# Tiles 28 and 29 by DMA transpose, tile 30's projection in one piece, the last four LoRA parts together

## Chip, cores, metric

One core of one Trainium2 chip. The metric is the device time of one execution in microseconds (us), as a median of the runs shown.

## What is computed

The input x has 128 samples of 32 channels x 512 values, so 4096 rows of 512. A small network on `cond_128` gives each sample a 32 x 32 mixing matrix and a bias per channel. The mixed rows go through a dense layer and a mixture of eight LoRA experts whose weights are the sparsemax of a router, and the result is added to x:

```python
h = gelu(cond @ W0 + b0); h = gelu(h @ W1 + b1)
att = softmax(h @ W2 + b2)
agg_w = einsum('bk,koi->boi', att, weight[..., 0]); agg_b = att @ bias_k
y = einsum('boi,bih->boh', agg_w, x) + agg_b[:, :, None]
base = einsum('bsd,od->bso', y, W_base) + b_base
weights = sparsemax(einsum('bsd,ed->bse', y, W_router) + b_router)
hh = einsum('bsd,edr->bser', y, lora_A)
out = x + base + einsum('bser,bse,ero->bso', hh, weights, lora_B)
```

## The kernel before

The 4096 rows are 32 tiles (0 to 31) of 128 rows. Every large product is made of three matmuls on values split into a high and a low part (high x high, high x low, low x high).

For a tile t the steps are these. `mix(t)` (TensorE, L622): eight matmuls that apply the mixing matrix and leave the transposed result in PSUM. `hi_y(t)` (ScalarE, L319) and `lo_y(t)` (VectorE, L478) split it into y_hi and y_lo. `project(t, first, last)` (TensorE, L628): 24 matmuls of 324 columns, which give the dense part, the 128 LoRA products and the 8 router values in two halves of a PSUM buffer; there are three such buffers (`BUFS`), tile t uses buffer t mod 3. `route(t)` (VectorE, L492): eight short instructions, sparsemax of the router values and its product with the LoRA values, written to `g`. Then g has to be transposed, and split into gT_hi and gT_lo (`lo_gT`, L487). `lora_out(t)` (TensorE, L650): six matmuls of 256 columns that add the experts' outputs to the dense part. `finish(t)` (VectorE, L517): adds PSUM to the residual in `xs`, which frees the buffer. SyncE stores the tile (L221).

The transposed g comes in one of two ways. For the tiles in `BY_DMA`, 1 to 27, ScalarE copies g into two planes of 16 bits (`part_g`, L337) and issues a DMA transpose; one tile later it joins the planes and makes gT_hi (`join_g`, L345). For the others TensorE transposes it (`transpose_g`, L639) and ScalarE makes gT_hi from PSUM (`hi_gT`, L333). For the tiles in `LATE`, 0 to 27, the LoRA output is computed two tiles later, at matmul 18 of tile t + 2; tile 28's stands at matmul 20 of tile 29.

GpSimd adds to `xs` the bias of the mixing step, scaled by ScalarE (`scale_csum`, L327, into `ab_row`), and then `b_base` (`residual`, L264). ScalarE's queue for a tile t is: hi_y(t+2), join_g(t-1), part_g(t), scale_csum(t+1). VectorE's is: route(t), lo_y(t+2), lo_gT(t-1), finish(t-1). All queues run in program order; semaphores join them.

At the end the order is written out by hand (L693 to L727). Tile 31 is projected in two column bands, the middle one with the router and LoRA columns first (`project_last(MID)`) and then the outer one. TensorE's order before is: half of tile 30, transpose of tile 29, middle band of tile 31, rest of tile 30, lora_out(29), transpose(31), seven outer matmuls, transpose(30), three outer matmuls, the band's LoRA part, two outer matmuls, the outer LoRA part, tile 30's LoRA in two halves. VectorE adds each of these four parts to the residual (L558, L560, L564) and SyncE and ScalarE store them.

Of the kernel before, what the change touches and what calls it, by code (L numbers as in the profile page):

```python
# [19 lines left out]
def adaln_ffn_program(nc: bass.Bass, x, cond, wk, proj, b_row, lora_b, consts, out):  # L20
    TOK, D = x.shape
    TILES = TOK // P
    C = D // P
# [7 lines left out]
    HALF = (proj.shape[1] // C - P) // 2  # L31
# [6 lines left out]
    EARLY = 8  # L38
    AHEAD = 6
    LAST = TILES - 1  # L40
    FIRST_TRANSPOSE_AT, TRANSPOSE_AT, LORA_AT, LATE_LORA_AT = 16, 12, 20, 18

    LATE = range(TILES - 4)


    BY_DMA = range(1, TILES - 4)
    SMALL = HALF - BH
    QUARTER = HALF // 2
    SIDE = QUARTER - SMALL
# [3 lines left out]
    with ctx:  # L53
# [46 lines left out]
        gT = sb("gT", [P, 2, P])  # L100
# [22 lines left out]
        def ps_out(t):  # L123
            b = 2 * (t % BUFS)
            return ps_o_all[:, b:b + 2, :]
# [9 lines left out]
        def ps_small(t):  # L135
            b = 2 * (t % BUFS) * 512 + HALF
            return ps_o_flat[:, b:b + 2 * (512 - HALF)].rearrange("p (h n) -> p h n", h=2)[:, :, 0:SMALL]

        def ps_gT(t):
            return ps_out(t)[:, 1, HALF:HALF + P]  # L140
# [7 lines left out]
        def route_scratch(bank, first):  # L148
            return [bank[:, first + n * E:first + (n + 1) * E] for n in range(5)]


        ps_mid_last, ps_outer_last = ps_out(LAST)[:, 0, 0:HALF], ps_out(LAST)[:, 1, 0:HALF]
# [3 lines left out]
        ps_gT_last = ps_y_all[:, LAST % 2, 256:256 + P]  # L156
# [161 lines left out]
        def _(act):  # L318
# [14 lines left out]
            def hi_gT(t, ps, count):  # L333
                act.wait_ge(gT_mm, count if t < BY_DMA[0] else count - len(BY_DMA))
                nc.scalar.copy(gT_hi[:, t % 2, :], ps).then_inc(gT_hi_done, 1)

            def part_g(t):  # L337

                p, n = t % 2, t - BY_DMA[0] + 1
                act.wait_ge(g_done, t + 1)  # L340
                nc.scalar.copy(g_parts[:, p, :, :], g[:, p, :].bitcast(U16).rearrange("p (n h) -> p h n", h=2)).then_inc(parted, 1)  # L341
                act.wait_ge(parted, n)
                act.dma_start_transpose(gT_parts[:, p, :, :], g_parts[:, p, :, :].rearrange("p h n -> p (h n)")).then_inc(gT_in, 16)
# [53 lines left out]
            for t in range(1, LAST - 1):  # L397
                hi_y(t + 2)
                if t - 1 in BY_DMA:
                    join_g(t - 1)  # L400
                if t in BY_DMA:
                    part_g(t)
                scale_csum(t + 1)
                if t not in BY_DMA:
                    hi_gT(t, ps_gT(t), t + 1)
                if t <= 4:
                    for j, s in quadrants[2 * t - 2:2 * t]:
                        cp = late_mix(nc.scalar.copy, j, s)
                    if t == 4:
                        cp.then_inc(mixm_act, 1)  # L410
            scale_csum(LAST)
            hi_gT(LAST, ps_gT_last, LAST)
            hi_gT(LAST - 1, ps_gT(LAST - 1), TILES)

            row = out_t[LAST].rearrange("p (h n) -> p h n", h=2)
            xs_last = xs[:, LAST:TILES + 1, :].rearrange("p t d -> p (t d)")
# [6 lines left out]
        def _(dve):  # L423
# [63 lines left out]
            def lo_gT(t, ps, count):  # L487
                dve.wait_ge(gT_hi_done, count)
                nc.vector.tensor_tensor(gT_lo[:, t % 2, :], ps, gT_hi[:, t % 2, :].bitcast(F32),
                                        ALU.subtract).then_inc(gT_lo_done, 1)  # L490
# [26 lines left out]
            def finish(t):  # L517
                dve.wait_ge(x_sum_done, t + 1)
                dve.wait_ge(out_mm, t + 1)
                nc.vector.tensor_tensor(xs[:, t, :].rearrange("p (h n) -> p h n", h=2), ps_base(t),  # L520
                                        xs[:, t, :].rearrange("p (h n) -> p h n", h=2), ALU.add).then_inc(out_done, 1)

            for t in range(LAST - 1):
                if t in (0, EARLY):
                    dve.wait_ge(zb_done, 1 if t == 0 else 2)
                route(t, ps_small(t), route_scratch(ps_out(t)[:, 0, :], HALF + SMALL), t + 1)
                lo_y(t + 2)
                if t - 1 in BY_DMA:
                    lo_gT(t - 1, gT[:, (t - 1) % 2, :], t)
                if t == 0:  # L530
                    late = slice(P // 2, P)
                    nc.vector.tensor_copy(agg_late[late], ps_agg[late, :, SPT * EARLY:]).then_inc(agg_dve, 1)
                    lo_gT(0, ps_gT(0), 1)
                    dve.wait_ge(lb_hi_done, 1)
                    nc.vector.tensor_tensor(lb_lo[:, 0:D], lb_raw[:, :], lb_hi[:, 0:D].bitcast(F32),
                                            ALU.subtract).then_inc(lb_lo_done, 1)
                    dve.wait_ge(mixm_zeroed, 2)
                    dve.wait_ge(agg_dve, 1)
                elif t not in BY_DMA:
                    lo_gT(t, ps_gT(t), t + 1)  # L540
                elif t <= 4:
                    for j, s in quadrants[2 * t - 2:2 * t]:
                        cp = late_mix(nc.vector.tensor_copy, j, s)
                    if t == 4:
                        cp.then_inc(mixm_dve, 1)
                if t - 1 in LATE:
                    finish(t - 1)
                if t not in LATE and t < LAST - 2:
                    finish(t)
            route(LAST, ps_small_last, route_scratch(ps_scratch_last, HALF), LAST)  # L550
            route(LAST - 1, ps_small(LAST - 1), route_scratch(ps_out(LAST - 1)[:, 0, :], HALF + SMALL), TILES)
            lo_gT(LAST, ps_gT_last, LAST)
            finish(LAST - 2)
            lo_gT(LAST - 1, ps_gT(LAST - 1), TILES)
            xs_last = xs[:, LAST:TILES + 1, :].rearrange("p t d -> p (t d)")
            dve.wait_ge(x_sum_done, TILES)
            dve.wait_ge(mid_mm, 1)
# [9 lines left out]
        def _(pe):  # L567
# [71 lines left out]
            def transpose_g(t, ps, count, start=False):  # L639
                pe.wait_ge(g_done, count)  # L640
                nc.tensor.matmul(ps, g[:, t % 2, :], ident, is_transpose=True, start=start, stop=True,  # L641
                                 skip_group_check=True).then_inc(gT_mm, 1)
# [7 lines left out]
            def lora_out(t):  # L650
                pe.wait_ge(gT_lo_done, t + 1)
                lora_half(t, 0)
                lora_half(t, 1).then_inc(out_mm, 1)
# [11 lines left out]
            for t in range(1, LAST - 1):  # L665
                pe.wait_ge(y_lo_done, t)
                if t == 1:
                    pe.wait_ge(csum_small_done, 1)
                    pe.wait_ge(csum_base_done, 1)
                if t == 2:  # L670
                    pe.wait_ge(agg_act, 1)
                    pe.wait_ge(agg_dve, 1)
                if t >= BUFS:
                    pe.wait_ge(out_done, t - BUFS + 1)
                at = FIRST_TRANSPOSE_AT if t == 1 else TRANSPOSE_AT
                project(t, 0, at)
                if t - 1 not in BY_DMA:
                    transpose_g(t - 1, ps_gT(t - 1), t)
                project(t, at, LATE_LORA_AT)
                if t == 2:  # L680
                    pe.wait_ge(lb_lo_done, 1)
                if t - 2 in LATE:
                    lora_out(t - 2)
                project(t, LATE_LORA_AT, LORA_AT)
                if t - 1 not in LATE:
                    lora_out(t - 1)
                project(t, LORA_AT, 6 * C).then_inc(proj_mm, 1)
                if t + 2 == EARLY:
                    pe.wait_ge(mixm_act, 2)
                    pe.wait_ge(mixm_dve, 2)  # L690
                mix(t + 2)

            pe.wait_ge(y_lo_done, LAST - 1)  # L693
            pe.wait_ge(out_done, LAST - BUFS)
            project(LAST - 1, 0, 3 * C)
            transpose_g(LAST - 2, ps_gT(LAST - 2), LAST - 1)

            def project_last(cols, ps, first, last):
                for m in range(first, last):
# [12 lines left out]
            pe.wait_ge(y_lo_done, LAST)  # L712
            pe.wait_ge(out_done, LAST - BUFS + 1)
            project_last(MID, ps_mid_last, 0, 3 * C).then_inc(proj_mm, 1)
            project(LAST - 1, 3 * C, 6 * C).then_inc(proj_mm, 1)
            lora_out(LAST - 2)
            transpose_g(LAST, ps_gT_last, LAST, start=True)
            project_last(OUTER, ps_outer_last, 0, 7)
            transpose_g(LAST - 1, ps_gT(LAST - 1), TILES)
            project_last(OUTER, ps_outer_last, 7, 10)  # L720
            pe.wait_ge(gT_lo_done, LAST)
            lora_last(ps_mid_base, mid).then_inc(mid_mm, 1)
            project_last(OUTER, ps_outer_last, 10, 3 * C)
            lora_last(ps_outer_base, outer).then_inc(outer_mm, 1)
            pe.wait_ge(gT_lo_done, TILES)
            for h in range(2):
                lora_half(LAST - 1, h).then_inc(half_mm, 1)  # L727

# [48 lines left out]
```

## Time and profile before

| | us |
|---|---|
| median of 3 runs | 180.84 (180.48 to 181.16) |
| the profiled execution | 180.53 |
| its span | 178.6 |
| TensorE matmul busy | 174.6 (98%) |
| VectorE busy | 109.9 (62%) |
| GpSimd busy | 96.9 (54%) |
| ScalarE busy | 84.1 (47%) |

The span runs from the first to the last instruction. What lies around it in the profiled execution is 180.53 - 178.6 = 1.9 us. Matmuls are pipelined, one begins before the last has ended, so the busy time of TensorE is no measure of its work; the chain of work that ended last counts each matmul only with what it adds.

### The profile page before, as it was taken

To read this page: it belongs to the slowest core of one execution; us is meant where nothing else is said; L and a number is where in the kernel's file an instruction comes from. 1 tells how busy PE (TensorE), PEld (TensorE's weight loads), DVE (VectorE), ACT (ScalarE), POOL (GpSimd) and SP (SyncE) were. 2 spreads that over 40 slices of the span, in tenths; PEclk is the share of its full clock that TensorE was granted. 3 is DMA by queue.
4 is the path that set the end of the run, shared out by engine and by line. 5 is a ranking of instruction groups with operands and counts; after the bars stand their busy time and mean duration, and the time that the engine had idled before them with its cause. 6 is when DMAs were issued, how large, how long until landed. Compare 5 with 4: busy or idle time off the path is not lost.

```text
span 178.6 us, 3421 instructions
## 1 busy us (share of the span) xinstructions
PE 174.6 (98%) x1244; PEld 169.8 (95%) x1244; DVE 109.9 (62%) x387; ACT 84.1 (47%) x181; POOL 96.9 (54%) x85
## 2 busy tenths in 40 slices
PE   8999999999999999999999999999999999999993
PEld 5569999999999999999999999999999999999992
DVE  0785997675666555566655555665555566655583
ACT  4778366666454335534533454454345535433410
POOL 8279995435555444455544445555444455546460
PEclk9999999999999999999999999999999999999999
DMA  5992023344334224443433344343234534220205
GB/s 188 343 354 106 4 82 113 86 138 132 117 133 124 85 83 127 132 126 125 124 89 100 101 136 132 117 132 111 94 80 135 133 118 134 73 77 10 108 4 176
DMA packets 18704, 21.36 MB, mean 120 GB/s; under 512 B 8992, under 2 KB 9888, under 8 KB 18688
## 3 DMA queue, kind: packets, MB, share of 16 engines
q1 hardware_dynamic: 10624, 19.16, 32.7%
q10 hardware_dynamic: 8064, 1.99, 5.3%
q8 instruction: 10, 0.16, 0.5%
q14 instruction: 6, 0.05, 0.1%
HBM read 10.98 MB, written 8.39 MB: 108 GB/s over the span
## 4 chain that ended last, share of the span: by engine, by line
PE 96%; DVE 2%; DVEq 0%; issue 0%
PE ps_o L635 60%; PE ps_y L620 15%; PE ps_o L646 12%; PE ps_o L702 2%; PE ps_o L579 2%; PE ps_o L573 2%; PE ps_o L660 1%; PE ps_o L616 1%; PE ps_o L708 0%; DVE wk_terms L441 0%; PE ps_y L589 0%; DVE xs L560 0%; PE ps_o L641 0%; PE ps_y L586 0%; DVE wk_signed L439 0%; PE ps_o L602 0%
## 5 line engine op out<-in xcount | busy, mean ns | idle before, releaser
L271 POOL TENSOR_TENSOR xs<-xs,ab_row 128x512 f32<-128x512 f32 x32 | 41.5, 1296 | 66.1 <-ACT ab_row L330 66.0
L635 PE MATMUL ps_o<-proj_hi,y_hi 128*128 128x324 f32 x240 | 57.7, 322 | 0.0
L635 PE MATMUL ps_o<-proj_hi,y_lo 128*128 128x324 f32 x240 | 55.3, 311 | 0.0
L635 PE MATMUL ps_o<-proj_lo,y_hi 128*128 128x324 f32 x240 | 55.1, 311 | 0.0
L520 DVE TENSOR_TENSOR xs<-ps_o,xs 128x512 f32<-128x512 f32 x30 | 20.7, 691 | 46.1 <-PE ps_o L646 46.0
L274 POOL TENSOR_TENSOR xs<-xs,b_base 128x512 f32<-128x512 f32 x32 | 41.7, 1304 | 4.6
L635 PEld LDWEIGHTS ps_o<-proj_hi,y_lo 128*128 128x128 f32 x240 | 40.5, 188 | 0.0
L635 PEld LDWEIGHTS ps_o<-proj_lo,y_hi 128*128 128x128 f32 x240 | 40.3, 188 | 0.0
L330 ACT ACTIVATE ab_row<-csum,abias 128x512 f32<-128x512 f32 x32 | 23.2, 726 | 34.4 <-issue 34.3
L635 PEld LDWEIGHTS ps_o<-proj_hi,y_hi 128*128 128x128 f32 x240 | 38.4, 189 | 0.0
L321 ACT CAST y_hi<-ps_y 128x512 fp32r<-128x512 f32 x31 | 18.2, 587 | 42.1 <-PE ps_y L620 42.1
L620 PE MATMUL ps_y<-mixm,xs 128*128 128x128 f32 x248 | 32.6, 274 | 0.0
L620 PEld LDWEIGHTS ps_y<-mixm,xs 128*128 128x128 f32 x248 | 31.3, 191 | 0.3 <-issue 0.2
L480 DVE TENSOR_TENSOR y_lo<-ps_y,y_hi 128x512 fp32r<-128x512 f32 x31 | 21.4, 691 | 0.8 <-ACT y_hi L321 0.8
L646 PE MATMUL ps_o<-lb_hi,gT_lo 128*128 128x256 f32 x62 | 17.4, 280 | 0.0
L646 PE MATMUL ps_o<-lb_hi,gT_hi 128*128 128x256 f32 x62 | 17.3, 279 | 0.0
L646 PE MATMUL ps_o<-lb_lo,gT_hi 128*128 128x256 f32 x62 | 17.3, 279 | 0.0
L348 ACT COPY gT<-gT_parts 128x256 uint16<-128x256 uint16 x27 | 13.2, 490 | 0.0
L646 PEld LDWEIGHTS ps_o<-lb_hi,gT_hi 128*128 128x128 f32 x62 | 11.6, 188 | 0.0
L646 PEld LDWEIGHTS ps_o<-lb_hi,gT_lo 128*128 128x128 f32 x62 | 11.6, 188 | 0.0
L646 PEld LDWEIGHTS ps_o<-lb_lo,gT_hi 128*128 128x128 f32 x62 | 11.6, 188 | 0.0
L341 ACT COPY g_parts<-g 128x256 uint16<-128x256 uint16 x27 | 10.8, 401 | 1.1 <-DVE g L513 1.1
(99 smaller groups left out, 159.3 us busy)
## 6 DMA issues: line engine op xcount, KB each, us to landing
xs<-x_in_dram SPq DMA_DIRECT2D x32, 256.0 KB, 3.0
out_dram<-xs SPq DMA_DIRECT2D x30, 256.0 KB, 2.0
proj_raw<-proj_dram SPq DMA_DIRECT2D x4, 388.0 KB, 5.1
gT_parts<-g_parts ACTq DMA_TRANSPOSE x27, 2.3
lb_raw<-lora_b_dram SPq DMA_DIRECT2D x1, 256.0 KB, 6.5
b_base<-b_row_dram SPq DMA_DIRECT2D x1, 256.0 KB, 7.0
cond_sb<-cond_dram SPq DMA_DIRECT2D x1, 206.0 KB, 2.4
wk_raw<-wk_dram SPq DMA_DIRECT2D x1, 192.0 KB, 4.4
```

The costliest lines, as they stand in the source:

```text
L271: nc.gpsimd.tensor_tensor(xs[:, t, :], xs[:, t, :], ab_row[:, t % 2, :], ALU.add).then_inc(x_ab_done, 1)
L274: nc.gpsimd.tensor_tensor(xs[:, t, :], xs[:, t, :], b_base[:, :], ALU.add).then_inc(x_sum_done, 1)
L321: nc.scalar.copy(y_hi[:, t % 2, :, :], ps_y(t % 2)).then_inc(y_hi_done, 1)
L330: nc.scalar.activation(ab_row[:, t % 2, :].rearrange("p (h n) -> p h n", h=2), csum_base, ACT.Copy, scale=abias[:, t, :]).then_inc(ab_row_ ...
L341: nc.scalar.copy(g_parts[:, p, :, :], g[:, p, :].bitcast(U16).rearrange("p (n h) -> p h n", h=2)).then_inc(parted, 1)
L348: nc.scalar.copy(gT[:, p, :].bitcast(U16).rearrange("p (n h) -> p h n", h=2), gT_parts[:, p, :, :]).then_inc(joined, 1)
L480: nc.vector.tensor_tensor(y_lo[:, t % 2, :, :], ps_y(t % 2), y_hi[:, t % 2, :, :].bitcast(F32), ALU.subtract).then_inc(y_lo_done, 1)
L520: nc.vector.tensor_tensor(xs[:, t, :].rearrange("p (h n) -> p h n", h=2), ps_base(t), xs[:, t, :].rearrange("p (h n) -> p h n", h=2), ALU. ...
L573: nc.tensor.matmul(ps_warm, one.broadcast_to([P, P]), one.broadcast_to([P, 2 * P]), start=True, stop=True)
L620: return nc.tensor.matmul(ps[:, c, :], xs[:, t, c * P:(c + 1) * P], mixm[:, t, :], start=True, stop=True)
L635: mm = nc.tensor.matmul(ps_half(t, h), a[:, t % 2, c, :], b[:, c, h, :], start=(m < 2), stop=(m >= 6 * C - 2), skip_group_check=True)
L646: mm = nc.tensor.matmul(ps_base(t)[:, h], a[:, t % 2, :], b[:, h * BH:(h + 1) * BH], start=False, stop=(n == 2), skip_group_check=True)
```

## The change

`LATE` becomes tiles 0 to 29 and `BY_DMA` tiles 1 to 29. So tiles 28 and 29 go through ScalarE and a DMA transpose, and their LoRA output stands at matmul 18 of the tile two on, where that is written in the loop (tile 27's) or by hand (tile 28's, in tile 30; tile 29's behind the middle band). Tile 30 is projected in one piece and ahead of tile 31's middle band, and route(30) comes ahead of route(31). The transposes of tiles 30 and 31 change places, and the outer band is projected to its end before one wait for both gT_lo; then the four LoRA parts follow each other.

```diff
-    FIRST_TRANSPOSE_AT, TRANSPOSE_AT, LORA_AT, LATE_LORA_AT = 16, 12, 20, 18
+    FIRST_TRANSPOSE_AT, TRANSPOSE_AT, LATE_LORA_AT = 16, 12, 18
-    LATE = range(TILES - 4)
+    LATE = range(TILES - 2)
-    BY_DMA = range(1, TILES - 4)
+    BY_DMA = range(1, TILES - 2)
...
-                if t in BY_DMA:
-                    part_g(t)
+                part_g(t)
                 scale_csum(t + 1)
-                if t not in BY_DMA:
-                    hi_gT(t, ps_gT(t), t + 1)
...
             scale_csum(LAST)
-            hi_gT(LAST, ps_gT_last, LAST)
-            hi_gT(LAST - 1, ps_gT(LAST - 1), TILES)
+            join_g(LAST - 2)
+            hi_gT(LAST - 1, ps_gT(LAST - 1), LAST)
+            hi_gT(LAST, ps_gT_last, TILES)
...
-                elif t not in BY_DMA:
-                    lo_gT(t, ps_gT(t), t + 1)
...
-                if t not in LATE and t < LAST - 2:
-                    finish(t)
-            route(LAST, ps_small_last, route_scratch(ps_scratch_last, HALF), LAST)
-            route(LAST - 1, ps_small(LAST - 1), route_scratch(ps_out(LAST - 1)[:, 0, :], HALF + SMALL), TILES)
-            lo_gT(LAST, ps_gT_last, LAST)
+            route(LAST - 1, ps_small(LAST - 1), route_scratch(ps_out(LAST - 1)[:, 0, :], HALF + SMALL), LAST)
+            lo_gT(LAST - 2, gT[:, LAST % 2, :], LAST - 1)
+            dve.wait_ge(parted, len(BY_DMA))
+            route(LAST, ps_small_last, route_scratch(ps_scratch_last, HALF), TILES)
+            lo_gT(LAST - 1, ps_gT(LAST - 1), LAST)
+            lo_gT(LAST, ps_gT_last, TILES)
             finish(LAST - 2)
-            lo_gT(LAST - 1, ps_gT(LAST - 1), TILES)
...
-                if t - 1 not in BY_DMA:
-                    transpose_g(t - 1, ps_gT(t - 1), t)
+                if t == 1:
+                    transpose_g(0, ps_gT(0), 1)
...
-                project(t, LATE_LORA_AT, LORA_AT)
-                if t - 1 not in LATE:
-                    lora_out(t - 1)
-                project(t, LORA_AT, 6 * C).then_inc(proj_mm, 1)
+                project(t, LATE_LORA_AT, 6 * C).then_inc(proj_mm, 1)
...
-            project(LAST - 1, 0, 3 * C)
-            transpose_g(LAST - 2, ps_gT(LAST - 2), LAST - 1)
+            project(LAST - 1, 0, LATE_LORA_AT)
+            lora_out(LAST - 3)
+            project(LAST - 1, LATE_LORA_AT, 6 * C).then_inc(proj_mm, 1)
...
             project_last(MID, ps_mid_last, 0, 3 * C).then_inc(proj_mm, 1)
-            project(LAST - 1, 3 * C, 6 * C).then_inc(proj_mm, 1)
             lora_out(LAST - 2)
-            transpose_g(LAST, ps_gT_last, LAST, start=True)
+            transpose_g(LAST - 1, ps_gT(LAST - 1), LAST)
             project_last(OUTER, ps_outer_last, 0, 7)
-            transpose_g(LAST - 1, ps_gT(LAST - 1), TILES)
-            project_last(OUTER, ps_outer_last, 7, 10)
-            pe.wait_ge(gT_lo_done, LAST)
+            transpose_g(LAST, ps_gT_last, TILES, start=True)
+            project_last(OUTER, ps_outer_last, 7, 3 * C)
+            pe.wait_ge(gT_lo_done, TILES)
             lora_last(ps_mid_base, mid).then_inc(mid_mm, 1)
-            project_last(OUTER, ps_outer_last, 10, 3 * C)
             lora_last(ps_outer_base, outer).then_inc(outer_mm, 1)
-            pe.wait_ge(gT_lo_done, TILES)
```

## Rows read from the trace of the kernel before

**Rows 1.** The page: the chain that ended last, shares by engine.

```profile
PE 96%; DVE 2%; DVEq 0%; issue 0%
```

**Rows 2.** Chain in order of time, one steady tile: start us, us, what.

```profile
154.83 2.68 PE ps_o L635 x18
157.51 0.71 PE ps_o L646 x6
158.22 0.89 PE ps_o L635 x6
159.11 0.89 PE ps_y L620 x8
```

**Rows 3.** The same chain, the end of the kernel.

```profile
161.78 0.11 PE ps_o L641
...
171.44 0.70 PE ps_o L646 x6
...
172.25 1.05 PE ps_o L702 x7
173.31 0.14 PE ps_o L641
...
173.89 0.31 PE ps_o L708 x3
...
174.53 0.47 PE ps_o L708 x3
```

**Rows 4.** Timeline of VectorE: start us, us, engine, line, op, out<-in.

```profile
158.33 0.69 DVE L520 TENSOR_TENSOR xs<-ps_o,xs 128x512 f32<-128x512 f32 x1 [1.83 <-PE ps_o L646]
...
171.48 0.17 DVE L497 TENSOR_TENSOR ps_o<-ps_o,zb 128x8 f32<-128x8 f32 x1 [0.20 <-PE ps_o L635]
...
172.77 0.29 DVE L513 TENSOR_TENSOR g<-hb,ps_o 128x128 f32<-128x128 f32 x1
172.98 0.28 DVE L489 TENSOR_TENSOR gT_lo<-ps_y,gT_hi 128x128 fp32r<-128x128 f32 x1
173.18 0.68 DVE L520 TENSOR_TENSOR xs<-ps_o,xs 128x512 f32<-128x512 f32 x1
173.78 0.29 DVE L489 TENSOR_TENSOR gT_lo<-ps_o,gT_hi 128x128 fp32r<-128x128 f32 x1
174.31 0.35 DVE L558 TENSOR_TENSOR xs<-ps_o,xs 128x188 f32<-128x188 f32 x1 [0.24 <-PE ps_o L708]
```

**Rows 5.** Chain in order of time: a matmul that waited for VectorE.

```profile
8.63 0.04 issue
8.67 0.31 PE ps_y L598
```

**Rows 6.** Timeline of ScalarE and its queue, one steady tile.

```profile
156.51 1.19 ACTq L343 DMA_TRANSPOSE gT_parts<-g_parts  x1
157.74 0.73 ACT L330 ACTIVATE ab_row<-csum,abias 128x512 f32<-128x512 f32 x1 [1.26 <-issue]
...
160.52 0.49 ACT L348 COPY gT<-gT_parts 128x256 uint16<-128x256 uint16 x1
161.04 0.30 ACT L350 CAST gT_hi<-gT 128x128 fp32r<-128x128 f32 x1
```

**Rows 7.** Line 343 from 120 to 160 us: the DMA transposes' landing.

```profile
DMA to landing us min/median/max: 2.3/2.3/3.8
```

**Rows 8.** Timeline of GpSimd, one steady tile.

```profile
158.61 1.28 POOL L271 TENSOR_TENSOR xs<-xs,ab_row 128x512 f32<-128x512 f32 x1 [2.44 <-ACT ab_row L330]
160.03 1.30 POOL L274 TENSOR_TENSOR xs<-xs,b_base 128x512 f32<-128x512 f32 x1
```

**Rows 9.** Windows: us, then busy by engine; at the end PEclk, DMA share, GB/s.

```profile
174.60:175.00 0.40, 0.40 (x5) 0.40 (x4) 0.06 (x1) 0.00 (x0) 0.00 (x0) 1.00 0.71 271
...
175.80:176.20 0.40, 0.00 (x0) 0.00 (x0) 0.39 (x2) 0.00 (x0) 0.00 (x0) 1.00 0.15 43
```

**Rows 10.** Line 221, all 30 full stores: landing.

```profile
DMA to landing us min/median/max: 2.0/2.0/4.5
```

## The prediction

> **What bounds the kernel now.** I read the page's chain of work that ended last first, then that chain in order of time, then the timeline of each engine at the end. The chain is 96% TensorE [rows 1], so the kernel is one long queue of matmuls, and an edit pays only if it shortens that queue or the few steps of VectorE and of the stores behind it. A tile of the steady part costs 2.68 + 0.71 + 0.89 + 0.89 = 5.17 us: 18 projection matmuls, the six of the LoRA output of the tile two back, the last 6 projections, and the mix of the tile two ahead [rows 2]. A projection matmul is thus worth 0.149 us. I take the end of tile 30's mix, 159.11 + 0.89 = 160.00, as the last common point: up to there both kernels run the same instructions. From 160.00 to the end of the last LoRA group of tile 31 at 174.53 + 0.47 = 175.00 the kernel of before spends 15.00 us, all on TensorE [rows 3]. The additions and stores behind 175.00 keep their order and shapes.
>
> **What is removed from TensorE.** Two transposes of g (tiles 28 and 29), 0.11 us each on the chain [rows 3]: -0.22. The outer projections of tile 31 are no longer cut by the middle band's LoRA part: before, from 173.45 to 175.00, 1.55 us; uncut, 5 projections at 0.149, 0.31 and 0.47 make 1.52: -0.03. The transpose that comes after the seventh outer projection cost 0.14 where an undisturbed one costs 0.11, since g came just late: -0.03 if g is in time. Sum of the removals: -0.28.
>
> **First new wait: the middle band of tile 31 behind tile 28's addition.** Before, lora_out(28) ran inside tile 29, and the addition that frees the PSUM buffer for tile 31 was long done. Now lora_out(28) stands at matmul 18 of tile 30. In times of this profile: mix(31) ends at 160.00 + 5.17 = 165.17, 18 projections of tile 30 at 167.85, lora_out(28) at 168.56, tile 30 at 169.45. VectorE starts such an addition 0.11 after the LoRA group ends (158.22 to 158.33) and takes 0.69 [rows 2, 4], so it is done at 169.36. The resumed matmul then ends 0.04 + 0.31 later, as the one resumed at 8.67 did [rows 5], at 169.71, where it would have ended at 169.60: +0.11. No row shows this wait itself. Its bounds are 0, if the restart hides behind the last matmul, and 0.25, if the restart pays a whole matmul (0.31) less the 0.06 by which the next one would have been ahead anyway; I take +0.13, near the resumed row. Everything queued behind it on TensorE moves with it.
>
> **Second new wait: lora_out(29) behind the DMA path.** Tile 29's g now goes through ScalarE's copy, a DMA transpose, two more ScalarE steps and VectorE. The steps keep their steady places two periods (10.34 us) later: the DMA is issued at 156.51 + 10.34 = 166.85, and lands 2.3 us later by the median of its kind [rows 6, 7], at 169.15. ScalarE is then in two ab_row steps (the first at 157.74 + 10.34 = 168.08, 0.73 each), to about 169.5; the join takes 0.49 and 0.30 [rows 6], so gT_hi(29) is there at 170.3. But lo_gT(29) stands on VectorE behind route(30), and this is the late term. A route starts 0.04 after its projections end (171.44 to 171.48), its g starts 1.29 after that, and the next instruction 0.21 after g starts [rows 3, 4]. Route(30) starts at 169.49, lo_gT(29) runs 170.99 to 171.28, and the resumed matmul ends at 171.28 + 0.04 + 0.28 = 171.60. The middle band ends at 169.45 + 0.13 + 12 x 0.149 = 171.37, and a flowing matmul would end at 171.49: +0.11, with bounds 0 and 0.25 as above.
>
> **Third new wait: the four LoRA parts behind gT_lo(31).** Lora_out(29) ends at 171.37 + 0.11 + 0.71 = 172.19, transpose(30) at 172.30, seven outer projections at 173.35. Route(31) runs from 171.41 to 172.99, so its g is in time, and transpose(31) ends at 173.46. Before, gT_lo was ready at 173.78 + 0.29 = 174.07, 0.62 after such a transpose ended at 173.45 [rows 3, 4]; now at 174.08. Five outer projections end at 173.46 + 0.74 = 174.20, and the band's first LoRA matmul would end at 174.30; waiting it ends at 174.08 + 0.04 + 0.27 = 174.39. I take +0.10, bounds 0 and 0.25. In the kernel of before this wait was covered, because the other tile's transpose came first.
>
> **The other engines.** VectorE: finish(29) now stands behind both lo_gT, from 174.00 to 174.69. The band's addition, 0.35 long, follows at 174.72 (the LoRA part ends at 174.61 and the addition starts 0.11 later, as 174.31 followed 174.20) [rows 3, 4]. It ends at 175.07, in front of the outer addition at about 175.11. So VectorE doesn't bind, but it gives a floor: without any stall of TensorE the outer addition could still not start before about 175.04, where it starts at 175.03 now. GpSimd: ab_row(29) and ab_row(30) now each stand behind a part_g, so residual(30) and residual(31) keep the steady phase. The steady additions at 158.61 and 160.03 [rows 8] become 168.95 and 170.37 for tile 30, and 171.67 and 173.09 for tile 31, done at 174.39. The band's addition waits for that at 174.72: 0.33 us of cover. ScalarE has idle time for the rest. The GPSIMD Engine Reference of the Trainium skill (Specifications) says that GpSimd shares SBUF interfaces with VectorE and contends with instructions that have two SBUF inputs. Of the moved work that is lo_gT(29), 0.29 us, beside residual(30): by that rule tile 31's sum comes at 174.68 instead of 174.39, which leaves the forecast as it is but takes most of the cover. No row of the steady part shows the two side by side.
>
> **The stores.** Tile 29's 256 KB are stored 0.82 later, as finish(29) moves from 173.18 to 174.00 [rows 4]. Its bytes ran from about 174.6, in a slice of 271 GB/s at 0.71 busy, which is 382 at full, and before the last four stores there was a nearly idle slice (0.15 busy) [rows 9]. From 175.45 tile 29 and the band (350 KB, 0.94 us at 382 GB/s) run to about 176.4 at best, and the last four stores want the engines from about 176.4. Bounds 0 and 0.25 us; I take +0.07. The Trainium skill, DMA: Bandwidth & Descriptors (Issuing engines are not separate DMA queues), says that DMAs of all issuing engines end on the same 16 engines and interleave: by it the overlap is shared by the last stores, and the price is the one above; were they apart, it would be nothing and the sum 0.07 less.
>
> **Sum.** -0.28 + 0.13 + 0.11 + 0.10 = +0.06 on TensorE (the walk above, 174.20 + 0.10 + 0.31 + 0.47 = 175.08, gives +0.08), and +0.07 in the stores: +0.15 us. The profiled execution took 180.53 us; so 180.68. The median of the runs shown is 0.31 above it, at 180.84, and the forecast on that footing is 180.99, in short 181.0.
>
> **Rivals.** *The stalls vanish* (restarts cost little, g is early): TensorE gains up to 0.28, but VectorE's order holds the end at +0.01, and without the store term the time is 180.85. For it speaks that each wait misses by only some 0.1 us; against it the resumed matmul in the rows. *Tile 29's transpose lands late.* It is now on a path with little time: the join must end by 170.99, and ScalarE needs 0.82 for it (160.52 to 161.34) [rows 6], so the DMA has until 170.17, 3.3 after its issue; from there each microsecond is a microsecond of TensorE. The slowest of its kind took 3.8 [rows 7], which gives 0.5 more, 181.5; a landing like the slowest store's 4.5 [rows 10] gives 1.2 more, 182.2. Against it: no load is left by then, and tile 27's store, issued at 164.2 (its LoRA group ends at 163.37, the addition 0.80 later) with the 2.0 of a store's median, has landed at 166.2, while the next one waits for 169.36. *GpSimd binds*: its sum of tile 31 is late by more than 0.33, for instance by 1 us; then the last additions start 0.7 later, 181.7. Against it: its two additions have had the same length throughout.
>
> **How the numbers follow.** Forecast 0.62, stalls vanish 0.22, late transpose 0.10 (about half of it beyond 0.9 us), GpSimd 0.04, something unseen 0.02. With all waits at their lower bound the change is worth -0.28 on TensorE, which VectorE holds to 0.0; with all at their upper bound it is -0.28 + 0.75 + 0.25 = +0.72. That is 180.8 to 181.6 on the footing of the median, and the three runs shown lie up to 0.36 from theirs, which is added below and 0.1 above, where the transpose at 3.8 is taken in too. The range is 180.5 to 181.7. The measurement can tell about 0.5%, 0.9 us, from no change: faster 0.03, same 0.88, slower 0.09.
>
> **What would show it.** In the changed trace, the chain should have no transpose for tiles 28 and 29, three short pauses (before the middle band, before lora_out(29), before the first LoRA part of tile 31) of about 0.1 us each, and an outer addition that starts near 175.1. A pause before lora_out(29) above 0.3 means the DMA; a band addition that waits for the GpSimd sum means that rival; an end more than 3.6 us behind the start of the outer addition means the stores. A change of more than 0.9 us either way would make the whole account wrong.

## The result and the profile after

The changed kernel takes 181.78 us in the median (181.60 to 181.92, 6 runs), the kernel before 180.75 (180.48 to 181.16, 6 runs). The ratio is 1.0064, with a 95% interval of 1.0047 to 1.0081: 1.03 us slower, where 0.15 was forecast and the range ended at 181.7. The profiled execution took 181.92 us.

The page of the changed kernel, its first lines and the chain's shares, which answer to the 96% of [rows 1]:

```profile
span 180.1 us, 3424 instructions
PE 175.1 (97%) x1242; PEld 169.0 (94%) x1242; DVE 110.4 (61%) x387; ACT 85.8 (48%) x185; POOL 96.8 (54%) x85
...
PE 92%; DMA 3%; DVE 2%; SPq 1%; issue 0%; DVEq 0%
```

The 3% of DMA are the first loads. They differ from one execution to the next: tile 30's mix ends at 160.00 in the profile of before, at 160.38 here, and at 159.56 in another execution of this same kernel below. Up to there nothing is changed but this start, so I read every kernel in two stretches: **A**, from the end of tile 30's mix to the start of the addition of tile 31's outer band, and **B**, from there to the end of the span (the span is given to 0.1 us, so B is good to 0.05 by its reading alone). Before, A is 15.03 and B 3.57. Here they are 15.92 and 3.80, together 1.12 more.

The chain of the changed kernel in order of time (start us, us, what), which answers to [rows 3]:

```profile
160.38 2.68 PE ps_o L631 x18
163.07 0.71 PE ps_o L642 x6
...
165.55 2.68 PE ps_o L631 x18
168.23 0.71 PE ps_o L642 x6
168.94 0.90 PE ps_o L631 x6
169.84 0.02 issue
...
171.16 0.29 DVE g L511
171.45 0.77 DVE gT_lo L487
172.22 0.04 issue
172.26 0.98 PE ps_o L642 x6
173.24 0.11 PE ps_o L637
173.35 1.06 PE ps_o L696 x7
174.41 0.11 PE ps_y L637
174.52 0.75 PE ps_o L696 x5
175.27 1.00 PE ps_o L702 x6
176.27 0.02 issue
176.30 0.50 DVE xs L556
```

The tiles up to 169.84 stand where the prediction put them (169.45 there, 0.38 for the later start of this execution). Then the chain leaves TensorE: it runs through route(30) and one lo_gT, which is on it with 0.77 us. The timeline of VectorE and, in the second fence, of GpSimd show that instruction and what stood beside it:

```profile
171.37 0.84 DVE L487 TENSOR_TENSOR gT_lo<-gT,gT_hi 128x128 fp32r<-128x128 f32 x1
172.13 0.16 DVE L495 TENSOR_TENSOR ps_o<-ps_o,zb 128x8 f32<-128x8 f32 x1
...
173.69 0.29 DVE L487 TENSOR_TENSOR gT_lo<-ps_o,gT_hi 128x128 fp32r<-128x128 f32 x1
```

```profile
170.77 1.29 POOL L274 TENSOR_TENSOR xs<-xs,b_base 128x512 f32<-128x512 f32 x1
172.02 1.33 POOL L271 TENSOR_TENSOR xs<-xs,ab_row 128x512 f32<-128x512 f32 x1
```

lo_gT(29) takes 0.84 where the median of its kind is 0.29, and ends at 172.21, 0.15 after GpSimd's addition to tile 30 ends at 172.06. The lo_gT with one input in PSUM takes 0.29 though GpSimd is adding then too. The kernel before had one such case, which I passed over because I read the median (view of line 489 of the kernel before; then its rows on VectorE and GpSimd):

```profile
L489 DVE TENSOR_TENSOR gT_lo<-gT,gT_hi x27: 291/293/669, 27.2 to 161.4; 128x128 fp32r<-128x128 f32 x27
```

```profile
27.16 0.67 DVE L489 TENSOR_TENSOR gT_lo<-gT,gT_hi 128x128 fp32r<-128x128 f32 x1
```

```profile
26.38 1.30 POOL L274 TENSOR_TENSOR xs<-xs,b_base 128x512 f32<-128x512 f32 x1
```

It ends at 27.83, again 0.15 after GpSimd's addition, which ends at 27.68.

### The profile page after: what moved, and what is told of

Its sections match the earlier page's. It is cut to its first block, busy times and chain, and to the rows that moved or that the text cites. A ratio compares the mean times of both kernels' runs of the same rounds, so it can differ in the third digit from the quotient of the medians.

```text
span 180.1 us, 3424 instructions
## 1 busy us (share of the span) xinstructions
PE 175.1 (97%) x1242; PEld 169.0 (94%) x1242; DVE 110.4 (61%) x387; ACT 85.8 (48%) x185; POOL 96.8 (54%) x85
## 4 chain that ended last, share of the span: by engine, by line
PE 92%; DMA 3%; DVE 2%; SPq 1%; issue 0%; DVEq 0%
PE ps_o L631 59%; PE ps_y L616 15%; PE ps_o L642 12%; DMA proj_raw<-proj_dram 3%; PE ps_o L575 1%; PE ps_o L696 1%; PE ps_o L612 1%; PE ps_o L656 1%; PE ps_o L702 1%; SPq L226 0%; DVE gT_lo L487 0%; DVE xs L556 0%; SPq L232 0%; SPq L230 0%; SPq L228 0%
## 5 line engine op out<-in xcount | busy, mean ns | idle before, releaser
L348 ACT COPY gT<-gT_parts 128x256 uint16<-128x256 uint16 x29 | 14.2, 491 | 0.0
L341 ACT COPY g_parts<-g 128x256 uint16<-128x256 uint16 x29 | 11.6, 401 | 1.1 <-DVE g L511 1.1
```

Of the source, the lines that this page charges most:

```text
L348: nc.scalar.copy(gT[:, p, :].bitcast(U16).rearrange("p (n h) -> p h n", h=2), gT_parts[:, p, :, :]).then_inc(joined, 1)
```

## The experiments

The theory: an instruction of VectorE with both inputs in SBUF is held until GpSimd's two-input addition has ended; here it costs 0.55 us on the path. Rivals: A, the bytes of tile 28's store, taken to leave SBUF at the same time, slow it; B, the long duration is a wait in disguise. The first four kernels ran together, with 180.78 us for the kernel before.

**The changed kernel again.**

> The changed kernel again, as the footing of this batch. Expected about 1.0 us above the kernel before (181.8 against 180.8), lo_gT(29) on VectorE 0.84 us long instead of 0.29, and a pause of about 0.6 us before lora_out(29).

Measured: 181.37 us, ratio 1.0036 (1.0023 to 1.0050); A 15.90 (159.56 to 175.46), B 3.84, lo_gT(29) 0.84. The stretches repeat within 0.04 us here, the whole time doesn't: its offset to before is 0.59 here and 1.03 above. From here on the stretches carry the verdicts.

**lo_gT(29) reads PSUM.**

```diff
+            nc.scalar.copy(ps_gT(LAST - 2), gT29).then_inc(gT_psum, 1)
             nc.scalar.copy(gT_hi[:, LAST % 2, :], gT29).then_inc(gT_hi_done, 1)
...
-            lo_gT(LAST - 2, gT[:, LAST % 2, :], LAST - 1)
+            dve.wait_ge(gT_psum, 1)
+            lo_gT(LAST - 2, ps_gT(LAST - 2), LAST - 1)
```

> The changed kernel, but ScalarE also copies the joined gT(29) into PSUM, and lo_gT(29) reads it from there: one SBUF input instead of two, all else in place. Theory (VectorE's two-SBUF-input instruction is held while GpSimd's two-input addition of residual(30) runs): lo_gT(29) falls from 0.84 to 0.29 us, lora_out(29) begins 0.55 earlier, the time is 0.5 us below the changed kernel, 181.3. Rival A (tile 28's store, whose bytes leave SBUF at the same moment, slows VectorE's SBUF access): gT_hi is still read from SBUF, so it stays between 0.6 and 0.84 and the gain is under 0.25 us. Rival B (the long duration is a wait in disguise, for gT_hi(29) or the join): one ScalarE step more makes it longer, and the time 0.2 to 0.3 us worse.

Measured: 181.13 us, ratio 1.0022 (1.0006 to 1.0039); A 15.39 (160.49 to 175.88), 0.51 less than the changed kernel. VectorE's row, beside GpSimd's addition that runs from 170.88 to 172.19:

```profile
171.48 0.28 DVE L494 TENSOR_TENSOR gT_lo<-ps_o,gT_hi 128x128 fp32r<-128x128 f32 x1
```

```profile
169.94 0.06 issue
169.99 2.04 PE ps_o L704 x12
172.03 0.77 PE ps_o L650 x6
```

The second fence is the chain of this kernel at the middle band. lo_gT(29) takes 0.28 us with GpSimd and the store in place and one ScalarE step more. That excludes B, and it speaks against A, as gT_hi still comes from SBUF. The whole time is 0.24 below the changed kernel's in these runs, less than the step in A; the twelve runs of this kernel lie between 180.76 and 182.39.

**GpSimd kept away from lo_gT(29).**

```diff
+            add_b(LAST - 1)
+            residual(LAST - 2)
+            add_b(LAST)
...
+            add_ab(LAST - 1)
+            pool.wait_ge(gT_lo_done, LAST - 1)
...
+            add_ab(LAST)
```

> The changed kernel, but GpSimd adds b_base to tiles 30 and 31 earlier, in its idle stretches, and adds ab_row to tile 31 only after lo_gT(29) is done: GpSimd stands still beside lo_gT(29), the same number of additions. Theory: lo_gT(29) 0.29 us, the time 0.5 us below the changed kernel, 181.3, as with the PSUM copy. Rival A (store traffic): lo_gT(29) stays 0.84 and the time 181.8. Rival B (a wait in disguise): the same, no change.

Measured: 181.69 us, ratio 1.0055 (1.0034 to 1.0075); A 15.77 (160.36 to 176.13). lo_gT(29) is 0.29 as the theory says, but the time isn't: the moved additions fell on the lo_gT of tiles 27 and 28. VectorE's three rows, then three of GpSimd's:

```profile
161.72 1.35 DVE L505 TENSOR_TENSOR gT_lo<-gT,gT_hi 128x128 fp32r<-128x128 f32 x1
...
167.26 1.01 DVE L505 TENSOR_TENSOR gT_lo<-gT,gT_hi 128x128 fp32r<-128x128 f32 x1
...
171.72 0.29 DVE L505 TENSOR_TENSOR gT_lo<-gT,gT_hi 128x128 fp32r<-128x128 f32 x1
```

```profile
160.38 1.30 POOL L275 TENSOR_TENSOR xs<-xs,b_base 128x512 f32<-128x512 f32 x1
161.62 1.30 POOL L324 TENSOR_TENSOR xs<-xs,b_base 128x512 f32<-128x512 f32 x1
...
166.80 1.31 POOL L324 TENSOR_TENSOR xs<-xs,b_base 128x512 f32<-128x512 f32 x1
```

The first lo_gT began at 161.72, 0.04 after the addition of 160.38 had ended, so one addition held it, the one from 161.62 to 162.92: it lasted 1.35 us, to 0.15 after that end, and this time lora_out(27) had to wait. The second ended at 168.27, 0.16 after the addition of 166.80. The expectation missed the time; the mechanism shows a second and third time.

**Tile 28's store held back.**

```diff
+                if t == LAST - 3:
+                    sp.wait_ge(gT_lo_done, LAST - 1)
                 sp.wait_ge(out_done, t + 1)
```

> The changed kernel, but SyncE issues tile 28's store only when lo_gT(29) is done, so that no bytes move beside it. Theory: lo_gT(29) stays at 0.84 us and the time at 181.8, within 0.15. Rival A (store traffic slows it): lo_gT(29) falls to 0.29 and the time by 0.5 us to 181.3.

Measured: 181.77 us, ratio 1.0051 (1.0039 to 1.0064); lo_gT(29) 0.83, A 15.89 (160.30 to 176.19). Nothing changes. The changed kernel's own trace says why: its bytes had left before lo_gT(29) began (windows in us, then busy by engine, at the end PEclk, DMA share and GB/s):

```profile
171.00:171.20 0.20, 0.20 (x4) 0.20 (x3) 0.17 (x2) 0.00 (x0) 0.20 (x1) 1.00 1.08 410
171.20:171.37 0.17, 0.17 (x3) 0.17 (x2) 0.17 (x2) 0.00 (x0) 0.17 (x1) 1.00 0.51 181
171.37:172.21 0.84, 0.54 (x4) 0.27 (x2) 0.84 (x4) 0.00 (x0) 0.84 (x2) 1.00 0.00 0
```

The last line is lo_gT(29) from its start to its end: 0 GB/s. So rival A falls in the changed kernel already, and this run adds only that the store's earlier bytes don't matter either.

**Tile 29 back on TensorE's transpose.**

```diff
-            project(LAST - 1, 0, LATE_LORA_AT)
+            project(LAST - 1, 0, TRANSPOSE_AT)
+            transpose_g(LAST - 2, ps_gT(LAST - 2), LAST - 1)
+            project(LAST - 1, TRANSPOSE_AT, LATE_LORA_AT)
```

The cut shows TensorE's part; ScalarE makes gT_hi(29) from PSUM again, and VectorE does lo_gT(29) and finish(28) ahead of route(30).

> The changed kernel, but tile 29's g is transposed by TensorE again (at matmul 12 of tile 30) and lo_gT(29) reads PSUM ahead of route(30): one part of the change undone. From the end of tile 30's mix to the start of the outer addition the changed kernel takes 15.90 us and the kernel before 15.03. Theory (the pause before lora_out(29) is 0.6 us, made of the held lo_gT): this pause is gone, the transpose costs 0.11, so 15.4, and the time about 0.5 us below the changed kernel. If the loss came from the order of the last four LoRA parts and not from tile 29's way, it would stay at 15.9 or above.

Measured: 181.36 us against 180.36 in this batch, ratio 1.0052 (1.0037 to 1.0068); A 15.42 (160.05 to 175.47). A falls by 0.50 as expected. The whole time shows half of it at most: it is 0.2 to 0.3 below the next two kernels, which ran beside it and in which A stays at 15.9.

**lora_out(28) four matmuls earlier.**

```diff
-            project(LAST - 1, 0, LATE_LORA_AT)
+            project(LAST - 1, 0, 14)
             lora_out(LAST - 3)
-            project(LAST - 1, LATE_LORA_AT, 6 * C).then_inc(proj_mm, 1)
+            project(LAST - 1, 14, 6 * C).then_inc(proj_mm, 1)
```

> The changed kernel, but lora_out(28) stands at matmul 14 of tile 30 instead of 18, so that its addition is done before the middle band needs the buffer. Theory (lo_gT(29) is timed by route(30) and GpSimd, not by TensorE): the pause before the band (0.27 us) goes and the pause before lora_out(29) grows by as much; from the end of tile 30's mix to the outer addition still 15.9 us, the time unchanged. Rival (pauses on TensorE add up, as the prediction's sum took them): 15.6 us, 0.27 faster.

Measured: 181.63 us, ratio 1.0072 (1.0051 to 1.0094); A 15.90 (159.85 to 175.75). The pause before the band is gone and nothing is gained: lo_gT(29) ends when it does, and TensorE waits there instead. Pauses in one queue don't add up when a later one hangs on something else.

**finish(29) between the last two lo_gT.**

```diff
+            finish(LAST - 2)
             lo_gT(LAST, ps_gT_last, TILES)
-            finish(LAST - 2)
```

> The changed kernel, but VectorE does finish(29) in its idle stretch between lo_gT(30) and lo_gT(31) and not behind them, so tile 29's store goes out about 1.1 us earlier. Theory (the store of tile 29 crowds the last four): the chain up to the outer addition stays at 15.9 us, and from the start of the outer addition to the end of the span 3.57 us as in the kernel before, instead of 3.80: 0.2 us less. If the last stores end where they end by themselves, 3.80 stays.

Measured: 181.57 us, ratio 1.0064 (1.0042 to 1.0087); A 15.88, B still 3.84 (175.46 to 179.3). Tile 29's store went out at 173.76 instead of 174.93, and B didn't come back to 3.57. How far this tells is set by the scatter of B: the seven executions with this store late and this ending have 3.80, 3.84, 3.82, 3.87, 4.01, 3.93 and 3.95, the two with it early 3.84 and, in the kernel with four repairs below, 3.70. So tile 29's store isn't the main part of the 0.23, and a part of up to about 0.1 is not excluded.

**The band's store left out.**

```diff
-            sp.wait_ge(mid_done, 1)
-            sp.dma_start(mid(out_t[LAST]), mid(xs_last)).then_inc(stored, 16)
```

> The changed kernel with finish(29) early, as before, and the store of tile 31's middle band left out (those 94 KB of the output are not written). From the start of the outer addition to the end of the span the changed kernel takes 3.84 us with tile 29's store early or late, and the kernel before 3.57. Theory (the band's store now runs 0.55 us ahead of the next two instead of 0.86, and its bytes crowd the last four): 3.6 us. Rival (the tail is longer for another reason, as the landing of the last stores alone): 3.84 stays.

Measured in one execution: 182.78 us in all, with tile 30's mix ending late, at 161.49; A 15.89; B 3.62 (177.38 to 181.0), as near to before as another execution with its ending comes (3.66, next). That points to the band's store, which now runs just ahead of the next two, as the one that crowds the last. One execution doesn't show it: with this store in place and finish(29) early, B was 3.84 in one execution and 3.70 in another.

**The kernel before, with the overlap made on purpose.**

```diff
                 pool.wait_ge(x_ab_done, t + 1)
+                if 2 <= t < LAST - 3:
+                    pool.wait_ge(y_hi_done, t + 2)
```

> The kernel before with one wait added: GpSimd's second addition of tiles 2 to 27 begins only when y_hi of the tile two on is there, 0.6 us later than by itself, so that it runs beside lo_gT of the tile before. Theory: in the steady part each lo_gT that reads gT and gT_hi from SBUF goes from 0.29 us to between 0.8 and 1.0 (until GpSimd's addition ends), while y_lo, one input of which is in PSUM, stays at 0.69 though it runs beside the same addition. The time stays within 0.2 us of the kernel before, since lora_out comes much later. Rival (contention hits whatever VectorE runs in SBUF, or the tail is special): y_lo grows too, or lo_gT stays at 0.29.

Measured: 180.71 us against 180.36, ratio 1.0012 (0.9996 to 1.0027). VectorE's groups by line, and its rows in one tile with GpSimd's in a fence of its own:

```profile
L491 DVE TENSOR_TENSOR gT_lo<-gT,gT_hi 128x128 fp32r<-128x128 f32 x27 | 22.9, 847 | 0.9 <-ACT gT_hi L352 0.3
L482 DVE TENSOR_TENSOR y_lo<-ps_y,y_hi 128x512 fp32r<-128x512 f32 x31 | 21.4, 690 | 0.8 <-ACT y_hi L323 0.8
```

```profile
144.75 0.69 DVE L482 TENSOR_TENSOR y_lo<-ps_y,y_hi 128x512 fp32r<-128x512 f32 x1
145.46 0.88 DVE L491 TENSOR_TENSOR gT_lo<-gT,gT_hi 128x128 fp32r<-128x128 f32 x1
```

```profile
144.88 1.31 POOL L276 TENSOR_TENSOR xs<-xs,b_base 128x512 f32<-128x512 f32 x1 [0.90 <-ACT y_hi L323]
```

The hold appears in the steady part: 26 of the 27 took 0.73 to 0.88 us and ended 0.14 to 0.15 after GpSimd's addition (here 145.46 + 0.88 = 146.34 against 146.19; the rows are rounded). The other one, at 160.97, began 0.04 after the addition that ended at 160.93, and took 0.29. y_lo, with one input in PSUM, runs beside the same addition at its usual 0.69. In the steady part the hold delays nothing that TensorE waits for, since lora_out wants the result later: A is 15.05. The medians differ by 0.35 us, more than the 0.2 expected, but the interval of the ratio takes in no change.

**Four repairs together**: the PSUM copy, lora_out(28) at 14, finish(29) early, and two outer matmuls ahead of lora_out(29).

```diff
             project_last(MID, ps_mid_last, 0, 3 * C).then_inc(proj_mm, 1)
+            project_last(OUTER, ps_outer_last, 0, 2)
             lora_out(LAST - 2)
             transpose_g(LAST - 1, ps_gT(LAST - 1), LAST)
-            project_last(OUTER, ps_outer_last, 0, 7)
+            project_last(OUTER, ps_outer_last, 2, 7)
```

> The changed kernel with four repairs together: lo_gT(29) reads a PSUM copy, lora_out(28) at matmul 14 of tile 30, finish(29) between the two last lo_gT, and the first two outer matmuls ahead of lora_out(29). Theory: with lo_gT(29) short and two matmuls to cover it, the pauses before the band and before lora_out(29) both vanish, and only the one before the last four LoRA parts (0.2 us) stays. From the end of tile 30's mix to the outer addition 15.1 to 15.2 us (kernel before 15.03, changed kernel 15.90); the stores behind it still take 3.84. In all 0.3 to 0.4 us above the kernel before, 181.1.

Measured: 180.79 us against 180.59, ratio 1.0006 (0.9990 to 1.0023); A 15.08 (159.82 to 174.90), B 3.70. Its chain shows no pause above 0.05 us up to the last four parts:

```profile
169.25 2.10 PE ps_o L704 x14
171.36 0.75 PE ps_o L650 x6
172.11 0.11 PE ps_o L645
172.22 0.75 PE ps_o L704 x5
172.97 0.16 PE ps_y L645
173.13 0.75 PE ps_o L704 x5
173.88 1.00 PE ps_o L710 x6
```

The 1.00 for six matmuls that cost 0.78 before [rows 3] is the one pause left.

**And tile 30's halves first of the last four.**

```diff
+            pe.wait_ge(gT_lo_done, LAST)
+            for h in range(2):
+                lora_half(LAST - 1, h).then_inc(half_mm, 1)
             pe.wait_ge(gT_lo_done, TILES)
             lora_last(ps_mid_base, mid).then_inc(mid_mm, 1)
             lora_last(ps_outer_base, outer).then_inc(outer_mm, 1)
```

> As the kernel with four repairs, and tile 30's two LoRA halves come first of the last four parts, behind a wait for gT_lo(30) alone, their additions and stores first too. Theory: their six matmuls cover the wait for gT_lo(31), so no pause of TensorE is left; the outer addition comes last and starts 15.6 us after the end of tile 30's mix, but only one addition and one pair of 81 KB stores stand behind it. From the end of tile 30's mix to the end of the span 18.5 to 18.6 us (kernel before 18.6): as fast as the kernel before, 180.8, perhaps 0.1 below. If the order of the last parts doesn't matter, it is as slow as with the four repairs.

Measured: 180.72 us, ratio 1.0009 (0.9987 to 1.0030). The last pause is gone (0.71 and 0.80 for the four parts), the outer addition starts 15.58 after the mix, and B is 3.18: 18.76 in all, as with the four repairs (18.78) and 0.2 more than expected. What TensorE gained the two last stores took: they landed 1.9 (SyncE's) and 2.3 us (ScalarE's) after their issue, where the same two of the kernel before took 1.8 and 2.0. Neither version can be told from the kernel before.

## Why the prediction was wrong

**The step that failed is the second new wait.** It found the right place, lora_out(29) behind lo_gT(29), and the right start (170.99 + 0.38 for the start of this execution is 171.37), but took 0.29 us for the instruction. It was 0.84, and the pause before lora_out(29) became about 0.62 instead of 0.11. The PSUM copy, which takes away the hold alone, gives back 0.51 of the 0.89 us that A lost. Step by step, counted from the end of tile 30's mix: the prediction's walk has the last LoRA part end after 175.08 - 160.00 = 15.08, the trace after 176.27 - 160.38 = 15.89. Of these 0.81 us, 0.55 are lo_gT(29) (its end at 11.28 and 11.83), 0.12 the restart of lora_out(29) behind it (0.91 and 1.03 to its end), 0.02 the way from there to gT_lo(31) (1.89 and 1.91), and 0.12 the restart of the last four parts (1.00 and 1.12).

The prediction's own sign would have misled here: it said that a pause above 0.3 before lora_out(29) means the DMA. The pause was 0.62, and gT_hi(29) had been ready at 170.51, 0.86 before lo_gT(29) began. It also said that more than 0.9 us would make the whole account wrong; the 1.03 did pass that, and what was wrong is the length of this one instruction and, less, the restarts and the stores.

**The rule was weighed with the roles turned round.** The prediction named the sharing of SBUF interfaces and the very pair of instructions, and let GpSimd pay. The rows of before and after show that GpSimd, which had started first, keeps its 1.29, and VectorE waits. The Trainium skill, SBUF — State Buffer (SBUF: two separate sides), says just that: the pair of ports is an exclusive lock that whichever instruction started first holds for its whole length, while the other blocks. By that rule lo_gT(29) ends after the addition, the 172.06 of the trace; measured 172.21. In the times of the walk GpSimd's addition ends at 170.37 + 1.30 = 171.67, 0.39 behind the 171.28 taken for lo_gT(29); with the 0.15 that the row at 27.16 shows behind such an end it is 0.54, and the sum would have been +0.69, which is within the range. The row at 27.16 was there to decide it.

**Restarts were taken too cheap.** The pause before the band was 0.13 in the sum and 0.28 in the trace (the band's last matmul ends 2.07 after tile 30's, 12 x 0.149 = 1.79 in flow), the one before the last four parts 0.10 and 0.22. Before the band the release came when the walk said (finish(28) done at 169.74, the walk's 169.36 and 0.38), and gT_lo(31) came as long after lora_out(29) as there. What costs more is the start of the stream: the band's twelve take 2.04 instead of 1.79, as the chain of the kernel with the PSUM copy shows without VectorE in it. The first matmul behind the wait has all of it, as the rows of TensorE at lora_out(29) in the changed kernel show:

```profile
172.26 0.39 PE L642 MATMUL ps_o<-lb_hi,gT_hi 128*128 128x256 f32 x1 [0.35 <-DVE gT_lo L487]
172.49 0.28 PE L642 MATMUL ps_o<-lb_lo,gT_hi 128*128 128x256 f32 x1
```

It ends at 172.65, 0.44 after lo_gT(29), where the walk took 0.04 + 0.28; the next ends 0.12 later, as in flow. The band's first ended 0.53 after its release, where the walk took 0.35. The row of before from which that price was taken, at 8.67, loads its weights in 0.12 us, and these two load theirs in 0.19; whether that is the reason no run shows. The first of these pauses cost nothing in the end, as the kernel with lora_out(28) at 14 shows. The walk has this too: without the 0.13 its lora_out(29) would still have been released at 171.28. Only the upper bound of the range adds the three waits as if each counted by itself.

**The stores** were 0.07 in the sum, and B grew by 0.23. The cause named, tile 29's store, was at most a small part of it. One execution points to the band's store instead; which store costs how much stays open, as B scatters by 0.1 us and more.

**What held:** the transposes and the cut of the outer band came off TensorE as costed (15.03 - 0.28 for what came off + 0.28 + 0.62 + 0.22 for the three pauses = 15.87, measured 15.92); the DMA transpose of tile 29 was in time (issued at 167.23, gT_hi ready at 170.51, wanted at 171.37); and GpSimd's sum of tile 31, at 174.79, stood 1.1 us ahead of the band's addition at 175.89. The rival that the stalls vanish did not come about. No rival was a slower VectorE, although both inputs for it stood in the text.

The whole time shows these steps blurred: the same kernel gave +1.03 and +0.59 us in two sets of runs.

## What to carry to other kernels

Where VectorE reads two operands from SBUF, look up what GpSimd does at that moment; if the result is wanted soon, put one operand in PSUM or move one of the two instructions, and see on whom the moved one falls. Read the longest of a group too, not the median alone: one row of 0.67 us in a group of 27 with a median of 0.29 pointed to the answer. An instruction that is held shows as a long instruction of its own engine, not as idle time before it. A path that moves from PSUM to SBUF, as with a DMA transpose in place of TensorE's, changes more than the engine that does the work.

## What the runs showed of the hardware that was not expected

A VectorE `tensor_tensor` of 128x128 with both inputs in SBUF took 0.29 us alone and 0.67, 0.73 to 0.88, 1.01 and 1.35 us beside GpSimd's addition, ending each time some 0.15 us after it by the spans of the profile; begun 0.04 us after an addition's end it took 0.29. Instructions with one input in PSUM kept their lengths (0.29 and 0.69). So did the GpSimd addition that held VectorE (1.28 to 1.30 us at the end of the kernel); the one queued right behind it took 1.33 or 1.34 in the six executions in which lo_gT(29) was held so, and 1.29 to 1.31 in those in which it wasn't. A stream of matmuls that had to wait for VectorE took 0.24 to 0.27 us more than the same stream in flow (2.04 for twelve that took 1.80 before, 0.95 to 0.98 for six that take 0.71), and it was all in the first matmul behind the wait.
